# A decoder layer with the step orders of all queues rewritten, a one-column Gelu placed among the exponentials, a lag of three steps at the end, and both final additions on VectorE

**Trace summary.** How to read it: one execution, slowest core, us unless ns; L and a number is a source line. 1 busy time by engine, 2 the same in 40 slices (tenths; PEclk the granted TensorE clock), 3 DMA queues, 4 the chain that set the end, 5 groups by cost and what they waited for, 6 DMA issues and landing times.

```text
span 257.7 us, 4030 instructions; the slowest of 8 cores (251.4 to 257.7 us)
## 1 busy us (share of the span) xinstructions
PE 238.3 (92%) x1369; PEld 163.4 (63%) x1369; DVE 158.8 (62%) x540; ACT 118.0 (46%) x190; POOL 118.2 (46%) x94
## 2 busy tenths in 40 slices
PE   6789989998889799999999799999989999999992
PEld 6779676535658335666644344543478989898881
DVE  5496966876567988796699859736253621315025
ACT  1333326454333340565568447679865263342120
POOL 6003499497757650039705001774455643724003
PEclk9999999999999889999999979999999999999998
DMA  6803888875591970950058193342405413220004
GB/s 141 267 16 73 266 170 176 230 192 172 118 182 22 246 121 32 195 128 1 5 178 107 23 227 41 108 131 93 145 20 163 163 36 128 86 80 0 3 0 163
DMA packets 26084, 29.93 MB, mean 116 GB/s; under 512 B 3536, under 2 KB 15440, under 8 KB 26064
## 3 DMA queue, kind: packets, MB, share of 16 engines
q1 hardware_dynamic: 26064, 29.68, 46.1%
HBM read 23.61 MB, written 5.77 MB: 114 GB/s over the span
## 4 chain that ended last, share of the span: by engine, by line
PE 49%; DVE 13%; issue 6%; ACT 2%; ACTq 0%; DVEq 0%
PE up L1059 12%; PE down L1075 11%; PE proj L884 7%; DVE max L782 6%; PE score L1001 3%; DVE cross_row_max L782 3%; PE proj L954 3%; PE score L1004 3%; PE heads_ps L1026 3%; PE max L973 2%; PE sums_ps L1026 2%; PE proj L957 1%; ACT probs L634 1%; DVE x_keep L870 1%; DVE e L867 1%
## 5 line engine op out<-in xcount | busy, mean ns | idle before, releaser
L782 DVE CUSTOM_DVE_ANT_0 max<-max,mask_q 128x256 f32<-128x256 f32 x128 | 50.1, 453 | 5.0 <-issue 5.0
L634 ACT ACTIVATE probs<-score,padc_f 128x512 f32<-128x512 f32 x56 | 37.2, 690 | 21.5 <-PE score L1004 20.7
L973 PE MATMUL max<-cross_k_blocks,q 128*128 128x512 f32 x64 | 33.2, 536 | 2.8 <-DVE cross_row_max L782 2.8
L854 DVE CAST hid<-h 128x256 fp32r<-128x256 f16 (+1 forms) x28 | 14.4, 521 | 34.2 <-ACT h L661 24.6
L535 POOL TENSOR_TENSOR w0r<-stage,w0r 128x1024 fp32r<-128x1024 f32 x8 | 19.6, 2464 | 30.4 <-ACT w0r L586 30.4
L1059 PE MATMUL up<-xf,w0r 128*128 128x256 f32 (+1 forms) x224 | 32.4, 299 | 1.1 <-ACT h L661 1.1
L1059 PEld LDWEIGHTS up<-xf,w0r 128*128 128x128 f32 x224 | 29.9, 190 | 4.0 <-issue 1.2
L1075 PE MATMUL down<-w1r,hid 128*128 128x512 f32 x128 | 31.4, 396 | 0.0
L661 ACT ACTIVATE h<-up,bias 128x256 f16<-128x256 f32 (+1 forms) x28 | 14.0, 504 | 32.6 <-PE up L1059 27.0
L535 POOL TENSOR_TENSOR w1r<-stage,w1r 128x1024 fp32r<-128x1024 f32 x8 | 19.3, 2427 | 18.5 <-ACT w1r L586 18.5
L1001 PE MATMUL score<-cross_q_stack,cross_k_stack 97*128 97x512 f32 x56 | 25.3, 468 | 1.8 <-DMA cross_q_stack<-cross_shift_t 1.7
(11 more groups left out here) (142 smaller groups left out, 408.3 us busy)
## 6 DMA issues: line engine op xcount, KB each, us to landing
stage<-in_w SPq DMA_DIRECT2D x16, 512.0 KB, 3.9
self_q_stack<-self_q_rows SPq DMA_DIRECT2D x12, 256.0 KB, 7.2
cross_q_stack<-cross_q_rows SPq DMA_DIRECT2D x12, 256.0 KB, 7.1
self_q_rows<-q SPq DMA_DIRECT2D x8, 256.0 KB, 3.6
cross_q_rows<-q SPq DMA_DIRECT2D x8, 256.0 KB, 3.3
x_keep<-in_x SPq DMA_DIRECT2D x4, 256.0 KB, 6.2
probs<-in_self_wq SPq DMA_DIRECT2D x2, 512.0 KB, 8.9
stage<-in_ctx_t SPq DMA_DIRECT2D x2, 512.0 KB, 6.8
```

Of the source, the lines that this page charges most:

```text
L634: act.activation(probs[:, place, u % 4, :], score_bank(A, m, u)[1][:, :], ACT.Exp, bias=pad, scale=A.scale).then_inc(A.exp_done, 1)
L782: mx = dve.tensor_tensor_reduce(one, one, mask_q[m][:, qt, :], 1.0, -FLOOR, ALU.add, ALU.max, A.row_max[:, qt, blk + j, c:c + 1])
L854: dve.tensor_copy(hid[:, n % RING, cols], h16[:, n % 2, cols]).then_inc(hid_ready, 1)
L973: mm = pe.matmul(out, q_parts[m][0][:, c, qt * P:(qt + 1) * P], A.k_blocks[m][:, blk:blk + nb, 0:width], start=True, stop=not A.causal)
```

**Timings so far.**

| | before |
|---|---|
| median of 3 runs | 259.42 us (258.4 to 259.83) |
| the profiled execution's own time | 259.41 us |
| its span, slowest core (of 251.4 to 257.7) | 257.7 us |
| PE busy | 238.3 us, 92% |
| PE weight loads busy | 163.4 us, 63% |
| DVE busy | 158.8 us, 62% |
| ACT busy | 118.0 us, 46% |
| POOL busy | 118.2 us, 46% |
| granted TensorE clock, mean of the slowest core | 0.984 |

**Computes.**

```python
x = x + self_attention(layernorm(x))           # 16 heads of 32, one shared key and value head, causal
x = x + cross_attention(layernorm(x), ctx)     # 32 heads of 16, 8 groups, a mask and a padding mask
X = layernorm(x).astype(float16)
D = gelu(X @ W0.T + bias0, approximate=False).astype(float16)   # 512 -> 2048
x = x + (D @ W1.T + bias1).astype(float16)                       # 2048 -> 512
```

**Modification.** The order texts of all five queues are rewritten. On the sync queue load_chunk 0 comes behind the first biases, and other loads, spills and stacks move by some places. ScalarE gets a new step, gelu_ahead, between the exponentials C1.0 and C1.1: a Gelu of one column of bias0 into a tile that nothing reads. TensorE does up 0-3 before out_project C1.0, where it did up 0-2, and splits ups and downs otherwise; values_group C0.7 moves ahead of score_unit C1.0. LAG goes from 2 to 3, so that downs 25, 26 and 27 are done tile by tile. VectorE does the residual addition of all four tiles, and GpSimd none.

```diff
-LAG = 2
+LAG = 3
...
-load_x 0, load_chunk 0, load_biases S, load_chunk 1-2, load_x 1, load_out_bias S, stack_k S0, load_biases C, load_chunk 3-4, spill_q S0,
-load_chunk 5, stack_q S0.0, stack_shift S0.0, stack_q S0.1, stack_k S1, stack_shift S0.1, load_chunk 6, spill_q S1, load_chunk 7,
-stack_q S1.0, stack_shift S1.0, load_chunk 8, spill_k C0, load_masks, load_chunk 9, stack_q S1.1, load_pad 0, load_out_bias C, stack_k C0,
-load_pad 1, stack_shift S1.1, spill_q C0, load_chunk 10, stack_q C0.0, stack_shift C0.0, load_ffn_biases, stack_q C0.1, spill_k C1,
-load_chunk 11, stack_k C1, stack_shift C0.1, spill_q C1, stack_q C1.0, stack_shift C1.0, load_chunk 12-13, stack_q C1.1, load_chunk 14-15,
-stack_shift C1.1, load_chunk 16-27
+load_x 0, load_biases S, load_chunk 0-2, load_x 1, load_chunk 3, load_out_bias S, load_chunk 4, stack_k S0, spill_q S0, load_biases C,
+stack_shift S0.0, load_pad 0, stack_q S0.0, load_chunk 5, stack_q S0.1, stack_shift S0.1, load_chunk 6-7, spill_q S1, stack_k S1,
+stack_shift S1.0, stack_q S1.0, load_chunk 8-9, load_masks, spill_k C0, stack_q S1.1, load_out_bias C, stack_k C0, load_chunk 10,
+stack_shift S1.1, load_chunk 11, load_pad 1, spill_q C0, load_ffn_biases, stack_q C0.0, spill_k C1, stack_shift C0.0, stack_q C0.1,
+stack_k C1, stack_shift C0.1, spill_q C1, load_chunk 12-13, stack_q C1.0, stack_shift C1.0, stack_q C1.1, stack_shift C1.1,
+load_chunk 14-27
...
-exponential C0.14-23, split_high 11, head_high C0.0, exponential C0.24-31, exponential C1.0-7, split_high 12-13, exponential C1.8-9,
-head_high C0.1, exponential C1.10-12, split_high 14, exponential C1.13-15, split_high 15, exponential C1.16-23, split_high 16,
-exponential C1.24-27, split_high 17, exponential C1.28-31, ffn_turned 0-1, head_high C1.0, gelu 0-1, split_high 18-19, gelu 2-3,
-head_high C1.1, gelu 4, split_high 20-21, gelu 5-9, split_high 22, ffn_turned 2-3, gelu 10-11, split_high 23, gelu 12-15, split_high 24,
-gelu 16, split_high 25, gelu 17-20, split_high 26-27, gelu 21-27
...
+q_high C1.0, split_high 10, q_high C1.1, exponential C0.12-13, split_high 11, exponential C0.14-31, exponential C1.0, gelu_ahead,
+exponential C1.1-3, head_high C0.0, exponential C1.4-7, split_high 12, exponential C1.8-9, split_high 13, exponential C1.10-11,
+head_high C0.1, exponential C1.12-14, split_high 14, exponential C1.15, split_high 15, exponential C1.16-23, split_high 16,
+exponential C1.24-27, split_high 17, exponential C1.28-31, ffn_turned 0-1, head_high C1.0, gelu 0-1, split_high 18, gelu 2, split_high 19,
+head_high C1.1, gelu 3-5, split_high 20, gelu 6, split_high 21, gelu 7-8, split_high 22, gelu 9-10, ffn_turned 2-3, split_high 23,
+gelu 11-14, split_high 24, gelu 15, split_high 25, gelu 16-20, split_high 26, gelu 21-22, split_high 27, gelu 23-27
...
-normalise C0.0, max_scan C1.10-16, shifts C1.0, max_scan C1.17-29, invert C0.1, normalise C0.1, max_scan C1.30-31, add_residual C0.0,
-shifts C1.1, add_residual C0.1, ffn_stats 0.0.1, invert C1.0, ffn_norm 0.0.1, normalise C1.0, invert C1.1, head_low C1.0, hidden 0-1,
-normalise C1.1, add_residual C1.0, hidden 2-4, head_low C1.1, add_residual C1.1, ffn_stats 1.0-1, hidden 5-6, ffn_norm 1.0, hidden 7,
-ffn_norm 1.1, hidden 8-27
...
+shifts C0.1, q_low C1.1, max_scan C1.0-10, invert C0.0, max_scan C1.11-16, shifts C1.0, max_scan C1.17-20, normalise C0.0,
+max_scan C1.21-25, invert C0.1, max_scan C1.26-29, normalise C0.1, max_scan C1.30-31, shifts C1.1, add_residual C0.0-1, ffn_stats 0.0.1,
+invert C1.0, normalise C1.0, ffn_norm 0.0.1, invert C1.1, hidden 0, head_low C1.0, normalise C1.1, hidden 1-3, head_low C1.1, hidden 4,
+add_residual C1.0-1, ffn_stats 1.0-1, hidden 5-8, ffn_norm 1.0-1, hidden 9-27
...
-values_group C0.4-5, max_unit C1.12, score_unit C0.25, max_unit C1.13, score_unit C0.26, max_unit C1.14, score_unit C0.27, max_unit C1.15,
-score_unit C0.28, max_unit C1.16, values_group C0.6, shift_turn C1.0, max_unit C1.17, score_unit C0.29, max_unit C1.18, score_unit C0.30,
-max_unit C1.19, score_unit C0.31, max_unit C1.20-21, score_unit C1.0, max_unit C1.22, score_unit C1.1, max_unit C1.23, score_unit C1.2,
-max_unit C1.24, score_unit C1.3, max_unit C1.25, values_group C0.7, max_unit C1.26, score_unit C1.4, max_unit C1.27, score_unit C1.5,
-max_unit C1.28-29, score_unit C1.6-7, max_unit C1.30-31, score_unit C1.8-9, values_group C1.0, out_project C0.0, score_unit C1.10-11,
-values_group C1.1, score_unit C1.12, shift_turn C1.1, score_unit C1.13, out_project C0.1, score_unit C1.14-15, values_group C1.2,
-score_unit C1.16-19, values_group C1.3, score_unit C1.20-23, values_group C1.4, score_unit C1.24-28, values_group C1.5, ffn_turn 0-1,
-score_unit C1.29-31, values_group C1.6-7, up 0-2, out_project C1.0, up 3-4, down 0-3, out_project C1.1, up 5-6, down 4, up 7-10,
-ffn_turn 2, up 11, ffn_turn 3, down 5-8, up 12-15, down 9-11, up 16-18, down 12-16, up 19-21, down 17-18, up 22-24, down 19-21, up 25,
-down 22-24, up 26-27, down 25
...
+score_unit C0.30, max_unit C1.19, score_unit C0.31, max_unit C1.20, values_group C0.6-7, max_unit C1.21, score_unit C1.0, max_unit C1.22,
+score_unit C1.1, max_unit C1.23, score_unit C1.2, max_unit C1.24, score_unit C1.3, max_unit C1.25, score_unit C1.4-5, max_unit C1.26-27,
+score_unit C1.6, values_group C1.0, max_unit C1.28, score_unit C1.7, max_unit C1.29, score_unit C1.8, max_unit C1.30, score_unit C1.9,
+max_unit C1.31, out_project C0.0, shift_turn C1.1, score_unit C1.10-11, values_group C1.1, score_unit C1.12-13, values_group C1.2,
+score_unit C1.14-15, out_project C0.1, score_unit C1.16-19, values_group C1.3, score_unit C1.20-24, values_group C1.4, score_unit C1.25-26,
+ffn_turn 0-1, score_unit C1.27-28, values_group C1.5, score_unit C1.29-31, values_group C1.6-7, up 0-3, out_project C1.0, down 0-1, up 4-7,
+out_project C1.1, down 2-4, up 8-10, ffn_turn 2, down 5, ffn_turn 3, down 6-7, up 11-12, down 8, up 13, down 9, up 14-15, down 10-13,
+up 16, down 14-15, up 17-18, down 16-17, up 19-21, down 18, up 22, down 19, up 23-27, down 20-24
...
+        first_gelu = sb(es, "first_gelu", [P, 1], F16)
...
-        e_ready, out_ready, stored = sem("e_ready"), [sem("out_ready0"), sem("out_ready1")], sem("stored")
+        e_ready, out_ready, stored = sem("e_ready"), sem("out_ready"), sem("stored")
...
-                sp.wait_ge(out_ready[t % 2], t // 2 + 1)
+                sp.wait_ge(out_ready, t + 1)
...
-            for t in range(0, TT, 2):
-                pool.wait_ge(e_ready, t + 1)
-                pool.tensor_tensor(x_keep[:, t // NT, t % NT, :], x_keep[:, t // NT, t % NT, :], e16[:, t, :], ALU.add).then_inc(out_ready[0], 1)
...
+            def gelu_ahead():
+
+                act.wait_ge(ffn_biases_in, 32)
+                act.activation(first_gelu[:, :], bias0[:, 0:1], ACT.Gelu)
...
-                dve.wait_ge(used, NSTEPS - 2 + t + 1)
+                dve.wait_ge(used, NSTEPS - LAG + t + 1)
                 dve.tensor_tensor(e16[:, t, :], down_ps[t][:, :], bias1[:, :], ALU.add).then_inc(e_ready, 1)
-                if t % 2:
-                    dve.wait_ge(e_ready, t + 1)
-                    dve.tensor_tensor(x_keep[:, t // NT, t % NT, :], x_keep[:, t // NT, t % NT, :], e16[:, t, :], ALU.add).then_inc(out_ready[1], 1)
+                dve.wait_ge(e_ready, t + 1)
+                dve.tensor_tensor(x_keep[:, t // NT, t % NT, :], x_keep[:, t // NT, t % NT, :], e16[:, t, :], ALU.add).then_inc(out_ready, 1)
```

More of the change, by code:

```diff
@@ L98 @@
+stack_shift S1.1, load_chunk 11, load_pad 1, spill_q C0, load_ffn_biases, stack_q C0.0, spill_k C1, stack_shift C0.0, stack_q C0.1,
+stack_k C1, stack_shift C0.1, spill_q C1, load_chunk 12-13, stack_q C1.0, stack_shift C1.0, stack_q C1.1, stack_shift C1.1,
+load_chunk 14-27
 """
 POOL_ORDER = """
-root S0, root S1, bias_residual S0.0, split_low 3, set_ones 0-1, split_low 4, bias_residual S0.1, bias_residual S1.0-1, split_low 5-6,
-k_spread C0, split_low 7-8, root C0, split_low 9, query_mask 0, bias_residual C0.0, query_mask 1, clear_stack 0, bias_residual C0.1,
@@ L102 @@
-clear_stack 1, root C1, bias_residual C1.0-1, k_spread C1, split_low 10-11, head_low C0.0, split_low 12-13, head_low C0.1, split_low 14,
-ffn_root 0.0.1, split_low 15-21, ffn_root 1.0-1, split_low 22-27
+root S0, root S1, bias_residual S0.0-1, bias_residual S1.0-1, set_ones 0, split_low 3, set_ones 1, split_low 4-7, k_spread C0, split_low 8,
+root C0, split_low 9, query_mask 0, bias_residual C0.0-1, clear_stack 0, query_mask 1, clear_stack 1, root C1, bias_residual C1.0-1,
+k_spread C1, split_low 10-11, head_low C0.0, split_low 12-13, head_low C0.1, split_low 14-15, ffn_root 0.0.1, split_low 16-21,
@@ L104 @@
+ffn_root 1.0-1, split_low 22-27
 """
 SCALAR_ORDER = """
[L106 to L109, removed]
@@ L110 @@
-split_high 10, turned_high C1.0, exponential C0.10, turned_high C1.1, exponential C0.11-12, q_high C1.0, exponential C0.13, q_high C1.1,
```

(57 more changed lines are left out.)

**Estimate beforehand.** The prediction took TensorE to bound the kernel and summed 259.4 - 0.7 (end) + 1.0 (table loads) - 0.8 (order moves) = 258.9 us. Its range was 257.0 to 260.9 us with 8 chances in 10.

**Effect.** Change in run time: +1.6%.

The changed kernel takes 263.92 us as a median of 4 runs (261.84 to 265.28), the kernel before 259.62 us beside it (258.4 to 260.4). The ratio is 1.0164, with a 95% interval of 1.01 to 1.0227: slower by 4.3 us. Every ratio and interval here is estimated from runs of the two kernels beside each other in which no die was slowed, so it is close to the quotient of the two medians but not equal to it.

A forecast was written before the change was run, and what follows sets the result against it.

The forecast's parts named there:

- TensorE bounds the kernel: Whole kernel: TensorE is busy for 92% of the span with unchanged instructions; only its waits and the end can gain.
- three loads would follow, two of them new: ScalarE, C1 exponentials to Gelus: one load for gelu_ahead, one back for Exp, the old one stays; 2.6 us more on ScalarE.
- The rival that both functions share a table: Gelu and Exp loads: they vanish from the path, 1.1 us is saved, time about 256.8 us; chance 0.15.
- the added loads would cost TensorE 1.0 us: TensorE at the C1 exponentials: two score banks hide part of the 2.6 us of loads, leaving an estimated 1.0 us.
- the moves in the orders would gain 0.8 us together: Queue orders: the shifted maxima wait and all other moves gain 0.8 us, with an error of over 1 us.
- The one gain that it named: TensorE's 1.7 us wait for the shifted maxima may shrink, as values_group C0.7 now precedes score_unit C1.0.
- The end, 0.7 us: Behind the last product: the last tile ends about 1.45 us behind TensorE in place of 2.18, gaining 0.7 us.
- The strongest way to the slower side: Loads at the score banks and moves: all 2.6 us of loads and 0.5 more are paid, giving 261.8 us.

**Why the prediction was wrong.**

The forecast was 258.9 us, no change, in a range up to 260.9. It came out at 263.92 against 259.62 us. **The main cause is the one-column Gelu ahead of 31 exponentials.** It makes ScalarE load Gelu's table and then Exp's again, 1.28 us each; TensorE runs out of free score banks and stands still for 2.5 us, and near the end of that wait its clock falls to half for 3.4 or 6.8 us. Put alone into the kernel before, that step made it 1.98% slower (interval 1.6 to 2.4%); taken out of the changed kernel, it left 0.2% of the 1.6% (interval -0.2 to 0.6%). A second cause, 1.1%, is that copies of the queries in self attention were put behind a wait on the sync queue.

- **That TensorE bounds the kernel: right.** Its 1369 products are the same, it is busy for 92% of the span before and after, and what moved the time was its waits and its clock.
- **That three loads would follow, two of them new, with nothing saved at the first real Gelu: right.** After has loads at 154.75, 156.26 and 193.26 us of the slowest core, and TensorE still waits 1.1 us at up 2, the first step that needs a Gelu to be done. That could be seen from the one load that the trace before has where Exp gives way to Gelu. The Trainium skill, "ScalarE: Activation LUTs", "Table sets: the hidden batching unit", lists exp and gelu in different sets; by that rule both loads come, and the trace agrees. The rival that both functions share a table fell with it. The Trainium skill, "ScalarE: Activation LUTs", "What ACT_TABLE_LOAD costs", states about 1283 ns for a load and 1380 ns for a drain, 2.66 us for each switch. The load is 1.28 us here, but the next exponential starts 2.81 us behind the end of the last one, with two loads and the 0.2 us Gelu between them, so no drain of that length shows, and the measurement decides.
- **That the added loads would cost TensorE 1.0 us: wrong, this is the first step that failed.** The mechanism was right and the size was not. The prediction let the two score banks, which TensorE's score units fill, hide more than half of the 2.6 us; but ScalarE was the engine that frees those banks, and both were full at once. ScalarE was away for 2.8 us, and TensorE, which could go on only when the first exponential behind the loads had ended, stood still for 2.5 us on all eight cores. The second part was left out: the granted clock fell from 2.4 to 1.2 GHz on every core, between 0.9 us ahead of the end of that wait and 1.9 us behind it. With the Gelu alone, the stretch of four exponentials behind it took 3.8 us more as a mean of the cores, 2.3 of idle time and 1.5 of slower products. The term should have been near 4 us.
- **That the moves in the orders would gain 0.8 us together: wrong, the second step.** On the sync queue the small copy of the shifts (the row maxima, which VectorE has to finish first) was put ahead of the 256 KB query copies in self attention, twice. As means of the cores, the later group of copies landed at 65.2 us in place of 59.4, and TensorE waited for the stacks at about 42 and 66 us, up to 2.8 us at one place. With the query copies first again they landed at 61.6 us, and the changed kernel took 259.65 us, by the ratios 1.1% less. This could be read from the diff: the queue issues in order, and a step that waits holds back all behind it. The prediction looked at one group of products that moved ahead of a score unit, and not at what stood behind which wait. The one gain that it named did come: TensorE's wait for the shifted maxima in the second batch's cross attention, 0.8 to 1.7 us on three cores before, was 1.1 us on one core after, and at most 0.5 us on any core with the Gelu out and the query copies first. What the remaining moves and the new end gained together is the 0.84% below; the moves were not measured apart from the end.
- **The end, 0.7 us: right in itself.** VectorE's last addition is 1.45 us behind TensorE, as worked out, in place of 2.18, and each of its additions takes 0.69 us without GpSimd beside it. As a mean of the cores the time from the last product to the end fell from 4.8 to 3.9 us. But the end alone in the kernel before gave nothing, 1.0022 (0.9982 to 1.0063), since TensorE then waits 1.3 us for the last cast; it needs the reordered downs ahead of it, and those came with the change.
- **The strongest way to the slower side, 261.8 us with both loads hitting TensorE and new waits from the moves, had the right mechanism and too small a price.** It paid both loads in full, 0.5 us of new waits and no clock, and "slower" as a whole had a chance of 0.22.

The sum can be closed with the runs. Without the Gelu and with the query copies first, the changed kernel took 255.93 us, and what remains of the change is 0.84% faster than the kernel before (interval 0.42 to 1.27%). Adding 1.1% for the copies and 1.4% for the Gelu gives 1.7%; the change was measured at 1.64%, with an interval of 0.6% to either side.

**What to carry to other kernels.**

Before you call a function early to load its table, make sure that no call of the old function follows: behind the last exponential and ahead of the first Gelu the same step cut TensorE's wait from 1.1 to 0.3 us (one run, in which no gain in the time is clear of noise), among the exponentials it cost some 4 us. On a queue that issues in order, put a large copy whose data are there ahead of a small one that still waits for an engine; two such pairs the wrong way round cost 1.1% here. And price a new wait of the bounding engine with the clock that may fall behind it, and a later start of a final stage with the work that is left to cover the engine it waits for.

**What the runs showed of the hardware that was not expected.**

- TensorE's wait of 2.5 us behind the loads, in a stage where it is otherwise busy, came with half clock on 21 of 22 cores: all sixteen cores of the two kernels with the new orders and the Gelu, and five of six with the Gelu alone. In the two kernels of the same orders without the Gelu none of 16 cores has half clock at that place. It came in lengths of 3.4 or 6.8 us, and where TensorE was busy it cost about half of that: 7 us with 6.3 of them at half clock had a mean granted clock of 0.55.
- Shorter waits may do it too: with the new end alone, two cores have half clock behind waits of 1.8 and 1.5 us for the cross stacks at 148 to 149 us, and one with a wait of 1.6 us has none.
- The clock can stay whole over 250 us: the last product was reached without any stretch at half clock on all eight cores of the kernel with both costs undone, and on three of eight of the kernel before.
